# A gated delta-rule layer: its pairs of heads in a pipeline of three stages

## What was changed

- A turn now grows pair n, does the grams of n+1 and the projections of n+2. The turn -1 does the grams of pair 0 beside projections of pair 1. Steps of the three are interleaved in each queue.
- `KQ0` exists twice. The banks are dealt anew: the gate's projection has bank 1 (bank 4 for pair 0), k is turned into bank 7, the output and its sum of squares have the gram banks 5 and 4, and k's sum of squares bank 0.
- The gate's two clamps (`clamp_u`, `excess_u`, DVE) become an absolute value and a relu on ACT, with softplus(u) = relu(u) + ln(1 + exp(-|u|)).
- `place_near` moves from ACT to POOL. The order of the first loads changes; out-projection weights 1 are loaded before those of pair 2's projections.
- In the turns that have projections of n+2, the `keep_warm` products are gone, but for the turn of pair 0, which keeps two.

```diff
-    KQ0, v2 = sb("KQ0", [P, 2, N]), sb("v2", [P, N])
+    KQ0, v2 = [sb(f"KQ0_{i}", [P, 2, N]) for i in range(2)], sb("v2", [P, N])
-    BX, BT, BU = bank[6], bank[7], bank[5]
-    BV1, BS, BO, BSS = bank[6], bank[7], bank[0], bank[1]
+    BX, BT, BU = bank[6], bank[7], bank[7]
+    BF = [bank[4] if n == 0 else bank[1] for n in range(PAIRS)]
+    BV1, BS, BO, BSS = bank[6], bank[7], bank[5], bank[4]
...
     @block.gpsimd
+        def place_near(n):
+            pool.wait_ge(*s_mask.at(n, 6))
...
+            for j in range(4):
...
+                pool.tensor_copy(NA[n % 2][q, :, q], near[q, :, 1, :]).then_inc(s_near.sem, 1)
-        def second(m):
-            block_decays(m, 2); block_decays(m, 4)
-            for i in range(2, 8):
...
-            decay_k_to_end(m)
-        for n in range(LAST):
-            m = n + 1
-            near_levels(n); far_levels(n); excess(m)
-            second(m)
+        for n in range(-1, LAST):
+            m, l = n + 1, n + 2
+            for g in (2, 4, 8, 16, 32, 64):
+                block_decays(m, g)
+            decay_k(m, 2, 0); decay_k(m, 2, 1)
+            if l <= LAST:
+                add_relu(l)
+            for i in range(3, 7):
                 decay_k(m, i, 0); decay_k(m, i, 1)
+            near_levels(m); decay_k(m, 7, 0); decay_k(m, 7, 1); place_near(m); decay_k_to_end(m); far_levels(m)
     @block.tensor
         def gram(n, i, heads=range(HEADS)):
             if i == 0:
...
-                if n >= 1:
-                    pe.wait_ge(*s_place.at(n - 1, 7))
+                if n == 0:
...
+                else:
+                    pe.wait_ge(*s_oln.at(n - 2, 1))
...
-            if i == 1 and n >= 1:
-                pe.wait_ge(*s_ktc.at(n - 1, 1))
-                pe.wait_ge(*s_ug.at(n - 1, 7))
+            if i == 1 and n >= 2:
+                pe.wait_ge(*s_on1.at(n - 2, 1))
         def output(n):
             if n < LAST:
-                pe.wait_ge(*s_conv[0].at(n + 1, 3 * HEADS))
+                pe.wait_ge(*s_place.at(n + 1, 3))
+                pe.wait_ge(*s_fc.at(n + 1, 2))
...
         for n in range(LAST):
-            m = n + 1
-            project(m, 1, 0); turn_k(n); project(m, 1, 1)
-            grow_x(n, 0); project(m, 0, 0); grow_t(n, 0); project(m, 0, 1)
...
-            grow_x(n, 5); gram(m, 0); keep_warm(pe, K, BQ); grow_t(n, 5); keep_warm(pe, K, BQ, 1, 2); k_sumsq(m); v_even(n)
-            gram(m, 1); turn_v(m); state(n); gram(m, 2); read_state(n)
...
-            output(n); gram(m, 5); gram(m, 6); o_sumsq(n); gram(m, 7); keep_warm(pe, K, BX, 1, 2)
+            m, l = n + 1, n + 2
+            grow_x(n, 0); k_sumsq(m); grow_t(n, 0)
+            [project(l, 4, 0); project(l, 4, 1)]          # in brackets: if l <= LAST, else keep_warm
+            grow_x(n, 1); gram(m, 0); grow_t(n, 1); [project(l, 0, 0)]
+            grow_x(n, 2); gram(m, 1); grow_t(n, 2); project_out(n - 1, 0)
+            grow_x(n, 3); gram(m, 2); grow_t(n, 3); project_out(n - 1, 1)
+            grow_x(n, 4); gram(m, 3); turn_v(m); grow_t(n, 4); [project(l, 0, 1)]
+            grow_x(n, 5); gram(m, 4); [project(l, 1, 0)]; grow_t(n, 5); project(m, 3, 0)
+            v_even(n); gram(m, 5); project(m, 3, 1); state(n); [project(l, 1, 1)]
+            gram(m, 6); read_state(n); [project(l, 2, 0)]
+            v_odd(n); gram(m, 7); [project(l, 2, 1)]
+            q_sumsq(n); output(n); turn_k(m); o_sumsq(n)
     @block.scalar
+        def abs_u(n):
+            act.wait_ge(*s_proj[4].at(n, HEADS))
+            for e in range(HEADS):
+                act.activation(head(um, e), head(BF[n], e), ACT.Abs, bias=const_of(n, e, 2)).then_inc(s_u.sem, 1)
+        def relu_u(n):
+            for e in range(HEADS):
+                act.activation(head(ex, e), head(BF[n], e), ACT.Relu, bias=const_of(n, e, 2)).then_inc(s_ex.sem, 1)
...
+        # a turn (n >= 1, l <= LAST), in order:
+            o_ln(n - 1); copy_x(n, 0); o_rsqrt(n - 1); k_norms(m); copy_x(n, 1); abs_u(l); relu_u(l); exp_u(l)
+            copy_x(n, 2); softplus(l); [table]; copy_x(n, 3); tanh(m, 2); decay(l); copy_x(n, 4); place_t(n); place_u(n)
+            q_square(m); tap(l, 0); copy_x(n, 5); v_even(n); tanh(l, 0); state(n); tanh_z(m); scale_z(m); tap(l, 1)
+            place_far32(m); v_odd(n); place_far64(m); tanh(l, 1); [table]; tap(l, 2); k_square(l); o_square(n); turned_k(m)
     @block.vector
+        # a turn (n >= 1, l <= LAST), in order:
+            first_level(m, 1); convs(m, 2, (1, 2)); grow(n, 0); gate_o(n - 1); convs(m, 2, (3,)); b_column(m)
+            grow(n, 1); first_level(m, 0); mask(m, 0); levels(m, 2); grow(n, 2); mask(m, 1); levels(m, 3); grow(n, 3)
+            silu(m, 2); mask(m, 2); levels(m, 4); grow(n, 4); scale_v(m); mask(m, 3); convs(l, 0, (1,)); levels(m, 5)
+            convs(l, 0, (2,)); grow(n, 5); convs(l, 0, (3,)); mask(m, 4); levels(m, 6); mask(m, 5); seed(m); silu(l, 0)
+            levels(m, 7); rhs_odd(n); z_gate(m); convs(l, 1, (1,)); last_level(m); convs(l, 1, (2, 3)); silu(l, 1)
```

More of the change, by code:

```diff
@@ L193, in pair_weights, with out_weights @@
                 sp.wait_ge(*s_proj[4].at(n - 2, HEADS))
[L194 to L210, removed]
-            if n >= 1:
-                pair_weights(n)
+            sp.dma_start(w_proj[n % 2][:, :, :, :], W["Wqkvg"][n]).then_inc(s_wproj[n % 2].sem, 16)
+            sp.dma_start(w_f2[n % 2][:, :], W["Wf2"][:, n * PW:(n + 1) * PW]).then_inc(s_wproj[n % 2].sem, 16)
+        def out_weights(n):
             if n >= 2:
@@ L215, in _, with first_weights @@
             sp.dma_start(w_out[n % 2][:, :, :], W["Wo"][n * PW:(n + 1) * PW, :].rearrange("(e p) d -> p e d", p=P)).then_inc(s_wout[n % 2].sem, 16)
[L216 to L219, removed]
+        def first_weights(m):
+            sp.dma_start(w_proj[0][:, m, :, :], W["Wqkvg"][0, :, m]).then_inc(s_wfirst[m].sem, 16)
+        sp.dma_start(xT[:, :, :], W["xT"].rearrange("(k p) t -> p k t", p=P)).then_inc(s_in.sem, 16)
+        sp.dma_start(conv_w[:, :, :, :], W["conv"]).then_inc(s_cin.sem, 16)
+        first_weights(0); first_weights(1)
+        sp.dma_start(w_f1[:, :, :], W["Wf1"].rearrange("(k p) e -> p k e", p=P)).then_inc(s_gin.sem, 16)
+        sp.dma_start(w_beta[:, :, :], W["Wb"].rearrange("(k p) e -> p k e", p=P)).then_inc(s_gin.sem, 16)
+        sp.dma_start(w_f2[0][:, :], W["Wf2"][:, 0:PW]).then_inc(s_wfirst[4].sem, 16)
+        for dst, src in ((alog[:, :], W["A_log"].broadcast_to([P, H])), (bg[:, :], W["bg"]), (dt_bias[:, :], W["dt_bias"]), (onw[:, :], W["o_norm_w"])):
+            sp.dma_start(dst, src).then_inc(s_hin.sem, 16)
+        first_weights(2)
+        sp.dma_start(T["table"][:, :], W["table"]).then_inc(s_table.sem, 16)
+        sp.dma_start(T["near_mask"][:, :], W["near_mask"]).then_inc(s_table.sem, 16)
+        first_weights(3)
+        pair_weights(1); out_weights(0); out_weights(1)
+        sp.dma_start(xres[:, :, :], W["x"].rearrange("(t p) d -> p t d", p=P)).then_inc(s_xin.sem, 16)
+        for dst, src in T["later_loads"]:
+            sp.dma_start(dst, src).then_inc(T["later_landed"], 16)
+        pair_weights(2)
+        for n in range(3, PAIRS):
+            pair_weights(n); out_weights(n - 1)
+        out_weights(LAST)
         T["load_moe0"](sp)
@@ L271, in near_levels @@
             pool.tensor_tensor(near_nl[:, 1:4, :, :], nb, by, ALU.mult).then_inc(s_nl.sem, 1)
+        def place_near(n):
+            pool.wait_ge(*s_mask.at(n, 6))
+            if n >= 2:
+                pool.wait_ge(*s_o.at(n - 2, 1))
+            for j in range(4):
+                q = quadrant(j)
+                if n == 0 and j == 0:
+                    pool.wait_ge(*s_pzero.at(0, 4))
+                if j >= 1:
+                    pool.wait_ge(*s_near.at(n, j))
+                pool.tensor_copy(NA[n % 2][q, :, q], near[q, :, 1, :]).then_inc(s_near.sem, 1)
+            pool.wait_ge(*s_near.at(n, 4))
         def far_levels(n):
@@ L333, in k_sumsq @@
             pe.wait_ge(*s_ksq.at(n, 1))
-            pe.wait_ge(*s_z.at(n, HEADS))
+            pe.wait_ge(*s_conv[0].at(n, 3 * HEADS))
             for c in range(4):
-                ins = pe.matmul(BV[:, c:c + 1], ksq[:, c * P:(c + 1) * P], K["ones"][:, 1, 0:1], start=True, stop=True)
+                ins = pe.matmul(BQ[:, c:c + 1], ksq[:, c * P:(c + 1) * P], K["ones"][:, 1, 0:1], start=True, stop=True)
             ins.then_inc(s_ssk.sem, 1)
@@ L350, in gram @@
                     for j in range(0, P, 32):
-                        ins = pe.matmul(out[j:j + 32, c * 32:(c + 1) * 32], k[:, t + j:t + j + 32], KQ0[:, 1, t + j:t + j + 32], start=True, stop=True)
+                        ins = pe.matmul(out[j:j + 32, c * 32:(c + 1) * 32], k[:, t + j:t + j + 32], KQ0[n % 2][:, 1, t + j:t + j + 32], start=True, stop=True)
                 ins.then_inc(s_gram.sem, 1)
                 return
-            if i == 1 and n >= 1:
-                pe.wait_ge(*s_ktc.at(n - 1, 1))
-                pe.wait_ge(*s_ug.at(n - 1, 7))
+            if i == 1 and n == 1:
```

(224 more changed lines are left out.)

142 lines of the change are left out of this document (64 added, 78 removed).

## The computation

```python
q = _l2norm(_short_conv(x @ Wq, conv_q)); k = _l2norm(_short_conv(x @ Wk, conv_k)); v = _short_conv(x @ Wv, conv_v)
beta = sigmoid(x @ Wb)
g = -exp(A_log)[:, None] * softplus(x @ Wf1 @ Wf2 + dt_bias);  gexp = exp(g)

def step(S, inp):                       # one token, every head
    q_t, k_t, v_t, ge_t, b_t = inp
    S = S * ge_t[..., None]
    kv = einsum('bhk,bhkv->bhv', k_t, S)
    upd = (v_t - kv) * b_t[..., None]
    S = S + einsum('bhk,bhv->bhkv', k_t, upd)
    return S, einsum('bhk,bhkv->bhv', q_t, S) * scale

on = rms_norm(o) * o_norm_w * silu(x @ Wg + bg)
return on @ Wo                          # _short_conv: 4 taps, then silu
```

## The kernel as it stood

| | before |
|---|---|
| time, median of 3 | 615.41 us (614.35 to 618.93) |
| the profiled execution: its time, its span | 617.15 us, 615.4 us |
| cores | 601.2 to 615.4 us, mean granted clock 0.956 to 0.983 |
| PE busy | 542.2 us (88%) |
| DVE busy | 356.7 us (58%) |
| ACT busy | 252.0 us (41%) |
| POOL busy | 141.4 us (23%) |

### One profiled run, no edit

One profiled execution on the slowest core, in us unless ns is written; L12 is line 12 of the kernel. 1 busy time (PEld: TensorE's weight loads), 2 busy tenths in 40 slices (PEclk: granted clock), 3 DMA queues, 4 the chain that ended last, 5 costly groups with the idle time before them and its releaser, 6 DMA issues. The chain is left out here.

```text
span 615.4 us, 15417 instructions; the slowest of 8 cores (601.2 to 615.4 us)
## 1 busy us (share of the span) xinstructions
PE 542.2 (88%) x6240; PEld 404.9 (66%) x6240; DVE 356.7 (58%) x930; ACT 252.0 (41%) x644; POOL 141.4 (23%) x230
## 2 busy tenths in 40 slices
PE   7888988889898899988898999998997688887985
PEld 5655766658566676766555788886435477776663
DVE  2667587775977769577721534343324656776322
ACT  2618367481755737467322311111444223233331
POOL 1160342614335242442600000000001311222000
PEclk9899698996989989799999999999999989999999
DMA  7800002011020200204200636200794000000000
GB/s 201 215 37 3 3 3 96 2 56 43 2 96 3 97 2 3 96 2 143 85 2 1 207 105 201 104 1 0 225 330 129 0 0 2 1 0 2 0 2 17
DMA packets 24078, 38.71 MB, mean 63 GB/s; under 512 B 4420, under 2 KB 17480, under 8 KB 22344
## 3 DMA queue, kind: packets, MB, share of 16 engines
q1 hardware_dynamic: 24008, 37.73, 19.3%
HBM read 37.46 MB, written 0.26 MB: 61 GB/s over the span
## 5 line engine op out<-in xcount | busy, mean ns | idle before, releaser
L59 PE MATMUL psum<-table 128*128 128x384 f32 (+1 forms) x216 | 86.8, 514 | 7.3 <-PEq L52 4.7
L329 PE MATMUL psum<-xT,w_proj 128*128 128x256 f32 x256 | 71.1, 408 | 2.8 <-DMA w_proj<-in_Wqkvg 2.8
L1175 PE MATMUL psum<-xT,moe_w_in 128*128 128x256 f32 x288 | 64.3, 380 | 0.0
L1175 PEld LDWEIGHTS psum<-xT,moe_w_in 128*128 128x128 f32 x288 | 54.4, 190 | 7.9 <-issue 0.7
L59 PEld LDWEIGHTS psum<-table 128*128 128x128 f32 x216 | 38.5, 200 | 25.8 <-issue 13.7
L329 PEld LDWEIGHTS psum<-xT,w_proj 128*128 128x128 f32 x256 | 47.6, 201 | 9.4 <-issue 3.5
L251 POOL TENSOR_TENSOR KQ<-KQ,tots 128x128 f32<-128x128 f32 x80 | 42.7, 546 | 26.4 <-PE psum L375 23.3
L817 DVE TENSOR_TENSOR KQP<-KQP,tots 128x256 f32<-128x256 f32 x80 | 38.0, 515 | 18.4 <-PE psum L375 17.7
L1186 PE MATMUL psum<-moe_w_down,moe_hid 128*128 128x256 f32 x160 | 37.9, 384 | 2.7 <-DVE moe_hid L1235 1.4
L1575 POOL TENSOR_TENSOR mha_qk<-mha_turned,mha_crossed 128x256 f32<-128x256 f32 x32 | 23.1, 723 | 72.9 <-DVE mha_crossed L1632 72.9
L1209 ACT ACTIVATE moe_th<-psum 128x256 f32<-128x256 f32 x32 | 12.3, 383 | 65.3 <-PE psum L1175 63.5
(11 more groups left out here) (276 smaller groups left out, 1133.9 us busy)
## 6 DMA issues: line engine op xcount, KB each, us to landing
w_proj<-in_Wqkvg SPq DMA_DIRECT2D x7, 1024.0 KB, 5.6
moe_w_in<-in_moe_gate SPq DMA_DIRECT2D x8, 512.0 KB, 4.3
moe_w_in<-in_moe_up SPq DMA_DIRECT2D x8, 512.0 KB, 5.8
moe_w_down<-in_moe_down SPq DMA_DIRECT2D x8, 512.0 KB, 6.8
w_out<-in_Wo SPq DMA_DIRECT2D x8, 256.0 KB, 3.2
mha_wq<-in_wq SPq DMA_DIRECT2D x1, 2048.0 KB, 9.7
mha_wk<-in_wk SPq DMA_DIRECT2D x1, 2048.0 KB, 17.3
mha_wv<-in_wv SPq DMA_DIRECT2D x1, 2048.0 KB, 22.5
```

The source lines that it names most:

```text
L59: pe.matmul(out[:, 0:blocks * P], K["ident"], K["ones"].rearrange("p m i -> p (m i)")[:, 0:blocks * P], start=True, stop=True)
L329: ins = pe.matmul(head(bk, e), w_proj[n % 2][:, m, k, e * P:(e + 1) * P], xT[:, k, :], start=(k == 0), stop=(k == 1))
L1175: ins = pe.matmul(bank[i % IN][:, m * TB:(m + 1) * TB], w_in[s][:, m, k, f * P:(f + 1) * P], xT[:, k, :], start=(k == 0), stop=(k == 1))
```

## A guess before measuring

Two serial stages, growing the inverse and the gram chain, were taken to bound the kernel; overlapping them saves 41 us over seven turns, less about 6 us: 615.4 - 41 + 6 is about 580 us, range 560 to 604.

## Measured

The kernel takes 661.42 us (median of 4 runs, 651.22 to 688.63), before 616.4 us (614.35 to 618.93): 1.06 times, interval 1.052 to 1.068. The factor compares only executions in which neither half of the chip was held at a lower clock than the other; the medians are over all. The profiled execution after took 651.22 us, the span of its slowest core is 649.4 us. The mean granted clock of the cores (the share of TensorE's full clock that it was given) fell from 0.956 to 0.983 to 0.849 to 0.906.

The account below looks back on a forecast made before the run.

Parts of the forecast that it names:

- A lower granted clock: PE without its warming products gets less clock, making the kernel slower; given little weight, mean clock 0.95, PE over nine tenths busy.
- 4.6 us a turn: Warming products taken off PE's work in each main-loop turn, leaving 29.0 of 33.6 us.
- The turn before: Main-loop period per pair before the change, 37.9 us, from v's turnings: growing 15.1 us, then the gram chain 22.8 us.
- the predicted 5.9 us a turn: Saving per main-loop turn from overlapping growing with the next pair's grams; 41 us over seven turns.
- The turn after: Main-loop period with both chains overlapped, 32 us: engines' own work plus some waits in shared in-order queues.
- The lock of the two chains: Main-loop queues' fixed order makes each step wait for the slower chain: 38.5 us a turn, 625 us; any slowdown over 1%: 0.09.
- The allowance of 6 us: Added for pair 1's filters in the first turn, a last turn without projections, and serial ends of the phase.
- DVE's 27.2 us: DVE's work in a main-loop turn: 29.0 us less the two clamps, 1.8 us, moved to ACT.
- nothing outside the turns would move: The rest of the program, after about 322 us, was taken as untouched by the change.

## Afterwards

### Why the prediction was wrong

**The cause of the outcome.** The change removes the dense products (`keep_warm` products, called warming products here, and projections of 128x256) that stood at the seam, the place where one turn of the main loop ends and the next begins. It puts there 2.4 us of idle PE time, followed by thin products: growing products of 32x32 blocks and sums with one output column. TensorE's granted clock falls there from 2.4 to 1.2 GHz in every turn and stays low for up to 31 us of a turn. Its mean in the turns went from 0.97 to 0.75, PE's busy time in a turn to 40.9 us, and the layer ended 26 us later (354.3 against 327.8 us). With four warming products of 128x384 at the seam, and nothing else altered, the clock came back to 0.91 and the layer ended at 330.1 us. The Trainium skill, "TensorE: Matmul & The Clock Gate", Part 1, says that "the default state is throttled, and activity releases the throttle". The trace agrees as far as the dense products at the seam brought the level back; it also shows the half level granted for up to 31 us in which PE's record read 100% busy, with thin products and projections mixed, so a busy record was not enough here.

**"A lower granted clock ... I give it little": the step that failed.** The prediction put the loss of clock without the warming products at next to nothing, as the mean clock was 0.95 and PE would stay over nine tenths busy. PE did stay busy, 40.9 of 43.9 us, and at a clock of 0.65. In these runs the busy share did not protect the clock; what PE did in its lightest stretches decided. The sum took the warming products as free to remove, 4.6 us a turn. That figure is from 37 us of trace, which hold five of them; a turn holds four, 3.6 us. In the old order their removal alone took the clock in the turns from 0.97 to 0.83 and made the layer 11 us longer (six cores that were otherwise undisturbed).

**The turn before was put at 37.9 us: too long.** That is the spacing of v's turnings on one core, the slowest, which had itself lost clock. Over eight cores a turn was 35.7 us, and 35.0 us at the full clock. By these means about 2 of the predicted 5.9 us a turn were not there to be had.

**The turn after was put at 32 us: near, where the clock holds.** With the seam filled, 26 turns at clock 1.00 took 33.6 us. So the overlap itself works, and is worth about 1.4 us a turn with the fill in it. What keeps it from 32 us was not isolated: PE has 31.0 of 33.3 us there, 2.75 us of them the fill, which stands where PE would wait anyway.

**The lock of the two chains** (each step waiting for the slower of growing and grams) was named as the strongest way to a slower kernel, at 625 us. The side was right, the mechanism not: at the full clock the interleaved order is shorter than the old one (33.6 against 35.0 us a turn), not longer.

**The allowance of 6 us for the first turn, the last turn and the ends** came near in its number: the first turn went from 37.3 to 42.5 us. How much of that is its added filters and how much its clock (0.93 to 0.78) was not separated, so the agreement may be luck. What was also right: DVE's 27.2 us (26.9), and that nothing outside the turns would move (by more than 2 us).

**Is it a gain once repaired?** Not shown. The best variant, with four warming products at the seam and six of 128x256 in growing steps 2 to 4, ended the layer at 326.5 us against 327.8 before, and one and the same kernel differed by 3.1 us between two chips. Its turns 2 to 6 took 34.8 us against 35.6, but its first turn 43.4 us against 37.3, at a mean clock of 0.84. No run filled the seam ahead of the first turn.

### What to carry to other kernels

Before removing or moving filler products on TensorE, look at the granted clock of each stretch and at what PE does in the lightest ones. Price a fall by the whole stretch that follows it: here PE worked at half clock for up to 31 us before the level came back. Put dense work first where the queue has its unavoidable wait, here between two turns: four products of 128x384 a turn there were worth 24 us, while six of 128x256 in the growing steps alone cost 6 us. Then look again, for the next lightest stretch may be the next to fall: with the seam filled, the same six products took away the falls that were left, and the layer ended 3.6 us earlier. And take the length of a loop's turn from all cores and from turns at full clock, not from the slowest core's mean.

### What the runs showed of the hardware

- The clock fell to half behind as little as 0.5 us of idle time where the products around it were 32x32 blocks and one-column products (the kernel after with the output's square moved ahead in ACT's queue, 17 of 40 turns). In the last turn of one core of each of the two kernels with four 128x384 products at the seam it fell with no idle time recorded in the 9 us ahead of it.
- Where the falls came depended on where the light stretches were. In the kernel after they came within 3 us of the first growing product of a turn, in all of 40 turns. With four 128x384 products at the seam they came in 14 of 40 turns, 8 to 17 us in; with six 128x256 products in the growing steps besides, in none. In the kernel before it was 17 of 40, 11 to 17 us in, and 40 of 40, also 11 to 17 us in, without the warming products of its main loop.
- In the kernel after, the clock stayed at half for 3 to 31 us in turns 2 to 6, while PE was recorded as 98 to 100% busy, each time behind the same 2.4 us of idle time; so the idle microseconds do not foretell the length of the low stretch. In the turns that had six 128x256 products more in the growing steps it stayed low for 17 us at most.
- Moving a 0.6 us square ahead of a 1.28 us table load in ACT's queue took 1.9 us off PE's wait for it (2.4 to 0.5 us). The tap of v, which then came later, delayed its filters on DVE, and PE waited up to 2.2 us for DVE one growing step later.
